# Three score banks, scores two steps ahead, and one expert bank in a fused attention and expert layer

## The diff under test

The score banks become three, one for each bank number of a head, so each bank is used once in a head. TensorE issues a head's scores two steps earlier than the maximum and the exponential that read them. Tanh comes one step after the transposes in place of the same step, and the multiply two steps after tanh as before; what hangs on them moves by one step. On VectorE the maximum now stands behind the multiply and ahead of all else in its step. The experts' two banks become one (`moebank`) while attention runs; from tile 61 on (`LATE_TILE`) up products alternate between two score banks and down products between `moebank` and the third. The offsets of an expert tile's parts become 1, 2, 3 or 2, 4, 5 steps while attention runs and 1, 4, 5 later. The folding of the weights at the start uses the one bank too.

```diff
-BEFORE_IN_BANK = [-1, 0, 0, 1]
+LAST_IN_BANK = [1, 3, 3, 4]
 SHARERS = [1, 3, 3, 4]
-T_LAG, STT_LAG = 7, 9
+SCORES_LAG, T_LAG, TANH_LAG, STT_LAG = -2, 7, 8, 10
-PV_AT = [16 * g + 25 for g in range(NG)]
-YT_AT = [16 * g + 27 for g in range(NG)]
+PV_AT = [16 * g + 26 for g in range(NG)]
+YT_AT = [16 * g + 28 for g in range(NG)]
+LATE_AT = STEPS * B + 4
-    TILE_AT.append([t0 + int(TILE_EVERY[u] * j) for j in range(TILES[u])])
-RELU_LAG = [2, 2, 1, 1, 1]
-DOWN_LAG = [5, 5, 4, 4, 4]
-KEEP_LAG = [7, 7, 5, 5, 5]
+    ats = []
+    for j in range(TILES[u]):
+        ats.append(t0 if not j else ats[0] + int(TILE_EVERY[u] * j) if ats[-1] < LATE_AT else ats[-1] + 2)
+    TILE_AT.append(ats)
+
+def lags(at, u):
+
+    return (1, 4, 5) if at >= LATE_AT else (2, 4, 5) if TILE_EVERY[u] > 5 else (1, 2, 3)
+
+RELU_AT, DOWN_AT, KEEP_AT = [[[at + lags(at, u)[k] for at in TILE_AT[u]] for u in range(len(UNITS))] for k in range(3)]
+LATE_TILE = sum(at < LATE_AT for ats in TILE_AT for at in ats)
...
-        sbank = ps("sbank", [P, 2, 512])
+        sbank = ps("sbank", [P, 3, 512])
-        upbank = ps("upbank", [P, 512])
-        dnbank = ps("dnbank", [P, 512])
+        moebank = ps("moebank", [P, 512])
+        def up_bank(n):
+
+            return sbank[:, n % 2, :] if n >= LATE_TILE else moebank[:, :]
+        def down_bank(n):
+
+            return (sbank[:, 2, :] if n % 2 and n >= LATE_TILE else moebank[:, :])[:, 0:C]
...
@@ ScalarE
-                    n, r = divmod(step - T_LAG - T_AT[c], NT)
+                    n, r = divmod(step - TANH_LAG - T_AT[c], NT)
                         tanh(n, c)
...
@@ VectorE: the maxima, moved up to stand right behind modulate
+                n, sub = divmod(step, NT)
+                for i in STEP_TILES[sub] if n < HEADS else []:
+                    w = P * (Q_ORDER[i] + 1)
+                    dve.wait_ge(s_scores, NT * n + SHARERS[i])
+                    v.tensor_reduce(nmax[:, n % ERING, i:i + 1],
+                                    sbank[:, Q_BANK[i], Q_COL[i]:Q_COL[i] + w], AX.X,
+                                    ALU.max, negate=True).then_inc(s_max, 1)
...
@@ TensorE
             def up(u, j):
-                if n:
-                    pe.wait_ge(s_mid, n)
+                if n < LATE_TILE:
+                    if n:
+                        pe.wait_ge(s_keep, n)
+                elif n < LATE_TILE + 2:
+                    pe.wait_ge(s_exp, NT * HEADS)
+                else:
+                    pe.wait_ge(s_mid, n - 1)
...
             def down(u, j):
                 pe.wait_ge(s_mid, n + 1)
-                if n:
+                if n == LATE_TILE:
                     pe.wait_ge(s_keep, n)
+                if n > LATE_TILE:
+                    pe.wait_ge(s_keep, n - 1)
...
+            def scores(n, i):
+                if i == 0 and h % GROUP == 0:
+                    pe.wait_ge(s_stack[h // GROUP], 144 * (b + 1))
+                if n and Q_COL[i] == 0:
+                    pe.wait_ge(s_exp, NT * (n - 1) + LAST_IN_BANK[i])
+                bank = sbank[:, Q_BANK[i], Q_COL[i]:Q_COL[i] + w]
...
-            for step in range(END):
-                n, sub = divmod(step, NT)
+            for step in range(SCORES_LAG, END):
+                n, sub = divmod(step - SCORES_LAG, NT)
                 for i in STEP_TILES[sub] if n < HEADS else []:
-                    if Q_COL[i] == 0 and BEFORE_IN_BANK[i] + NT * n > 0:
-                        pe.wait_ge(s_exp, BEFORE_IN_BANK[i] + NT * n)
-                    bank = sbank[:, (CHUNKS * n + Q_BANK[i]) % 2, Q_COL[i]:Q_COL[i] + w]
+                    scores(n, i)
```

More of the change, by code:

```diff
@@ L49 @@
 K_RUNS = [(0, 3), (3, 2), (5, 1)]
-T_LAG, STT_LAG = 7, 9
+SCORES_LAG, T_LAG, TANH_LAG, STT_LAG = -2, 7, 8, 10
 T_AT = [0, 1, 3]
-PV_AT = [16 * g + 25 for g in range(NG)]
-YT_AT = [16 * g + 27 for g in range(NG)]
-XT_AT, Q_AT, K_AT, V_AT = -31, -29, -27, -20
-YOT_AT, PROJ_AT, LN1_AT, POW1_AT, LN1B_AT = 77, 79, 80, 81, 83
-T1T_AT, H_AT, GATE_AT = 84, 86, 88
+PV_AT = [16 * g + 26 for g in range(NG)]
+YT_AT = [16 * g + 28 for g in range(NG)]
+XT_AT, Q_AT, K_AT, V_AT = -31, -29, -27, -19
+YOT_AT, PROJ_AT, LN1_AT, POW1_AT, LN1B_AT = 78, 80, 81, 82, 84
+T1T_AT, H_AT, GATE_AT = 85, 87, 89
 UNITS = [(0, 1), (2, 3), (4, 5), (6,), (7,)]
@@ L71 @@
 WROW = W1ROW + W2ROW
-ROUTE_AT = [STEPS * (bs[-1] + 1) + 26 for bs in UNITS]
+ROUTE_AT = [STEPS * (bs[-1] + 1) + 27 for bs in UNITS]
 CNT_AT = [r + 4 for r in ROUTE_AT]
@@ L92 @@
 for u in range(len(UNITS)):
-    g0 = max([TILE_AT[u][-1] + KEEP_LAG[u] + 4] + [g[-1] + 1 for g in GATHER_AT])
+    g0 = max([KEEP_AT[u][-1] + 4] + [g[-1] + 1 for g in GATHER_AT])
     for s in SCATTER_AT[u + 1:]:
@@ L137 @@
 SLOT_STORES = SLOT_LOADS
-KEPT_AT = [TILE_AT[u][j] + KEEP_LAG[u] for u in range(len(UNITS)) for j in range(TILES[u])]
+KEPT_AT = [at for ats in KEEP_AT for at in ats]
 WLOAD_AT = [[max([IDS_AT[u] + 2] + ([KEPT_AT[TILE0[u] + j - WBUF] + 1] if TILE0[u] + j >= WBUF else []))
@@ L151, in mod_place, with at_tiles @@
     return GROUP + j if n // GROUP % 2 and j < MRING - GROUP else j
-def at_tiles(step, lags):
-    return [(u, j) for u in range(len(UNITS)) for j in range(TILES[u]) if TILE_AT[u][j] + lags[u] == step]
+def at_tiles(step, table):
+    return [(u, j) for u in range(len(UNITS)) for j in range(TILES[u]) if table[u][j] == step]
 def at_batch(step, offset):
@@ L504, in _ @@
                     last = min(XG * (g + 1), TILES[u]) - 1
-                    if step == TILE_AT[u][last] + KEEP_LAG[u] + 1:
+                    if step == KEEP_AT[u][last] + 1:
                         n = last + 1 - XG * g
@@ L734, in _ @@
                     act.wait_ge(s_wiT, 1)
-                    a.activation(wiT[:, :], dnbank[:, 0:C], ACT.Copy).then_inc(s_wiT, 1)
+                    a.activation(wiT[:, :], moebank[:, 0:C], ACT.Copy).then_inc(s_wiT, 1)
                 for e in range(E):
@@ L740, in _ @@
                             act.wait_ge(s_fmul, e - 1)
-                        a.activation(w2T[:, e % 2, :], dnbank[:, :], ACT.Copy).then_inc(s_fturned, 1)
+                        a.activation(w2T[:, e % 2, :], moebank[:, :], ACT.Copy).then_inc(s_fturned, 1)
                 if step == C2_AT + 1:
                     act.wait_ge(s_fturn, E + 1)
-                    a.activation(b2T[:, :], dnbank[:, 0:E], ACT.Copy).then_inc(s_fturned, 1)
+                    a.activation(b2T[:, :], moebank[:, 0:E], ACT.Copy).then_inc(s_fturned, 1)
                 for b in at_batch(step, XT_AT):
@@ L771, in _ @@
                     a.activation(ering[:, n % ERING, P_OFF[q]:P_OFF[q] + w],
-                                 sbank[:, (CHUNKS * n + Q_BANK[i]) % 2, Q_COL[i]:Q_COL[i] + w], ACT.Exp,
+                                 sbank[:, Q_BANK[i], Q_COL[i]:Q_COL[i] + w], ACT.Exp,
                                  bias=nmax[:, n % ERING, i:i + 1],
@@ L882, in _ @@
                         modulate(n, c)
-                for u, j in at_tiles(step, KEEP_LAG):
+                n, sub = divmod(step, NT)
[5 more added lines that the diff above has]
+                                    ALU.max, negate=True).then_inc(s_max, 1)
+                for u, j in at_tiles(step, KEEP_AT):
                     n = TILE0[u] + j
@@ L889, in _ @@
                     v.tensor_tensor(yb[:, m % 2, j % XG, :], wt[:, n % WBUF, W1ROW + NC * C:WROW],
-                                    dnbank[:, C * (j % XG):C * (j % XG + 1)], ALU.subtract).then_inc(s_keep, 1)
-                for u, j in at_tiles(step, RELU_LAG):
+                                    down_bank(n), ALU.subtract).then_inc(s_keep, 1)
+                for u, j in at_tiles(step, RELU_AT):
                     n = TILE0[u] + j
@@ L895, in _ @@
                         dve.wait_ge(s_down, n - MIDRING + 1)
-                    v.tensor_tensor(mid[:, n % MIDRING, :, :], upbank[:, :].rearrange("p (c s) -> p c s", s=P),
+                    v.tensor_tensor(mid[:, n % MIDRING, :, :], up_bank(n).rearrange("p (c s) -> p c s", s=P),
                                     wt[:, n % WBUF, DM:DM + NC].unsqueeze(2).to_broadcast([P, NC, P]), ALU.min)\
@@ L903, in _ @@
                     dve.wait_ge(s_wgf, 1)
-                    v.tensor_copy(wgf[:, :], upbank[:, 0:E])
-                    v.tensor_tensor(bgf[:, :], upbank[:, E:2 * E], bg[:, :], ALU.add).then_inc(s_wgf, 1)
+                    v.tensor_copy(wgf[:, :], moebank[:, 0:E])
+                    v.tensor_tensor(bgf[:, :], moebank[:, E:2 * E], bg[:, :], ALU.add).then_inc(s_wgf, 1)
                 for e in range(E):
@@ L908, in _ @@
                         dve.wait_ge(s_fmul, e + 1)
-                        v.tensor_copy(w2f[:, NC * e:NC * (e + 1), :].rearrange("p c d -> p (c d)"), upbank[:, :])\
+                        v.tensor_copy(w2f[:, NC * e:NC * (e + 1), :].rearrange("p c d -> p (c d)"), moebank[:, :])\
                             .then_inc(s_folded, 1)
@@ L912, in _ @@
                     dve.wait_ge(s_fmul, E + 1)
```

(60 more changed lines are left out.)

## The program it belongs to

```python
att = einsum('bhqd,bhkd->bhqk', q, k) / sqrt(hd)          # causal mask
probs = softmax(att)
fire = sigmoid(softplus(steepness) * (probs - abs(threshold) * 0.1))
mod = probs * (fire + sigmoid(leak) * (1 - fire))
mod = mod / (sum(mod) + 1e-8)
y = einsum('bhqk,bhkd->bhqd', mod, v) @ W_proj + b_proj
x = layernorm(x + y)
h = x @ W_in + b_in
route = normalised top 2 of softmax(h @ W_gate + b_gate)   # of 8 experts
eout_e = relu(h @ W1_e + b1_e) @ W2_e + b2_e
x = layernorm(x + (sum_e route_e * eout_e) @ W_out + b_out)
```

## Where the time went without the edit

| what | value |
|---|---|
| median of 3 runs | 1002.58 us |
| the profiled execution's own time | 1000.48 us |
| its span | 998.4 us |
| PE (TensorE) busy | 708.7 us (71%) |
| DVE (VectorE) busy | 698.1 us (70%) |
| ACT (ScalarE) busy | 632.5 us (63%) |
| POOL (GpSimd) busy | 577.6 us (58%) |
| chain that ended last: PE, DVE, ACT, issue, POOL, DMA | 29%, 23%, 15%, 12%, 11%, 7% |

### One profiled run, no edit

How to read it: one execution, slowest core, us unless ns; L and a number is a source line. 1 busy time by engine, 2 the same in 40 slices (tenths; PEclk the granted TensorE clock), 3 DMA queues, 4 the chain that set the end, 5 groups by cost and what they waited for, 6 DMA issues and landing times.

```text
span 998.4 us, 18569 instructions
## 1 busy us (share of the span) xinstructions
PE 708.7 (71%) x5666; PEld 558.8 (56%) x5729; DVE 698.1 (70%) x1948; ACT 632.5 (63%) x1631; POOL 577.6 (58%) x787
## 2 busy tenths in 40 slices
PE   3477787677577678777776868777777787777670
PEld 1355555445454457665566556556566676676660
DVE  3287866786977677888687767887786986554441
ACT  3399868996689687867786858657775674200110
POOL 5257645764598574536784867547783675243503
PEclk9999897996779799997998989899998897998996
DMA  2812101100231234432544344333434564677761
GB/s 78 245 54 84 60 27 39 49 27 27 81 98 43 67 91 138 140 98 70 148 132 134 99 130 147 93 95 95 131 98 128 154 183 144 194 248 246 234 214 39
DMA packets 95448, 114.79 MB, mean 115 GB/s; under 512 B 11075, under 2 KB 62838, under 8 KB 95350
## 3 DMA queue, kind: packets, MB, share of 16 engines
q1 hardware_dynamic: 91254, 105.22, 35.5%
q0 software_dynamic: 4096, 8.40, 2.7%
HBM read 89.39 MB, written 24.71 MB: 114 GB/s over the span
## 4 chain that ended last, share of the span: by engine, by line
PE 29%; DVE 23%; ACT 15%; issue 12%; POOL 11%; DMA 7%; SPq 2%; ACTq 0%; POOLq 0%; DVEq 0%; PEldq 0%
ACT ering L771 7%; POOL ering L564 6%; DVE nmax L1022 6%; PE tbank L1078 5%; DVE modt L823 5%; PE upbank L1121 5%; PE dnbank L1131 5%; PE misc L1091 4%; ACT tring L695 3%; PE misc L1101 2%; POOL slot_in L627 2%; PE sbank L1146 2%; POOL w2f L637 2%; PE misc L1108 2%; DVE w2f L896 2%
## 5 line engine op out<-in xcount | busy, mean ns | idle before, releaser
L564 POOL TENSOR_TENSOR ering<-ering,rden 128x512 f32<-128x512 f32 (+3 forms) x512 | 358.0, 723 | 289.0 <-DVE rden L810 286.9
L771 ACT ACTIVATE ering<-sbank,nmax 128x512 f32<-128x512 f32 (+3 forms) x512 | 268.8, 530 | 98.9 <-DVE nmax L1022 93.9
L695 ACT ACTIVATE tring<-tbank,hb,hs 128x512 f32<-128x512 f32 (+1 forms) x384 | 265.0, 710 | 68.3 <-PE tbank L1078 64.8
L1022 DVE TENSOR_REDUCE nmax<-sbank 128x1 f32<-128x512 f32 (+3 forms) x512 | 236.7, 483 | 93.4 <-PE sbank L1148 91.9
L823 DVE SCALAR_TENSOR_TENSOR modt<-tring,ha,tbank 128x512 f32<-128x512 f32 (+1 forms) x384 | 249.4, 649 | 67.4 <-ACT tring L695 60.2
L1146 PE MATMUL sbank<-kstack,qstack 128*128 128x256 bf16 (+3 forms) x449 | 126.3, 313 | 150.1 <-ACT ering L771 134.4
L1078 PE MATMUL tbank<-ident,ering 128*128 128x128 f32 x1280 | 218.0, 295 | 15.5 <-POOL ering L564 9.3
L1078 PEld LDWEIGHTS tbank<-ident,ering 128*128 128x128 f32 x1280 | 156.1, 153 | 40.2 <-POOL ering L564 15.5
L1146 PEld LDWEIGHTS sbank<-kstack,qstack 128*128 128x128 bf16 x512 | 52.7, 103 | 203.9 <-ACT ering L771 165.9
L1121 PE MATMUL upbank<-xgT,wt 128*128 128x128 f32 x792 | 114.0, 290 | 19.4 <-DMA wt<-w_folded 13.9
L1131 PE MATMUL dnbank<-wt,w2f 128*128 128x128 f32 x792 | 116.4, 295 | 9.4 <-DVE yb L889 8.3
(11 more groups left out here) (158 smaller groups left out, 689.5 us busy)
## 6 DMA issues: line engine op xcount, KB each, us to landing
wt<-w_folded SPq DMA_DIRECT2D x99, 320.0 KB, 3.3
wt<-L_ffn_W_pack SPq DMA_DIRECT2D x99, 258.0 KB, 2.8
qstack<-q_scratch SPq DMA_DIRECT2D x192, 32.0 KB
xg<-slot_in SPq DMA_DIRECT2D x21, 256.0 KB, 3.1
slot_out<-yb SPq DMA_DIRECT2D x21, 256.0 KB, 4.1
q_scratch<-qpart SPq DMA_DIRECT2D x24, 128.0 KB
k_scratch<-kpart SPq DMA_DIRECT2D x24, 128.0 KB
kstack<-k_scratch SPq DMA_DIRECT2D x32, 96.0 KB
```

The source lines that it names most:

```text
L564: g.tensor_tensor(e, e, rden[:, n % ERING, i:i + 1].to_broadcast([P, w]), ALU.mult).then_inc(s_prob, 1)
L695: a.activation(tring[:, m % TRING, 0:w], tbank[:, c, 0:w], ACT.Tanh, bias=hb[:, n % H:n % H + 1], scale=hs[:, n % H:n % H + 1]).then_inc(s ...
L771: a.activation(ering[:, n % ERING, P_OFF[q]:P_OFF[q] + w], sbank[:, (CHUNKS * n + Q_BANK[i]) % 2, Q_COL[i]:Q_COL[i] + w], ACT.Exp, bias=nm ...
L1022: v.tensor_reduce(nmax[:, n % ERING, i:i + 1], sbank[:, (CHUNKS * n + Q_BANK[i]) % 2, Q_COL[i]:Q_COL[i] + w], AX.X, ALU.max, negate=True). ...
```

## Forecast, written ahead of the run

No engine was taken to bound the attention; the loop of waits through two score banks set the pace. 1002.6 us less 55 us in the attention and 3 us behind it gave 945 us, range 905 to 982 us.

## Measured

Slower: a run takes 1.3% more time than it did.

The changed kernel takes 1013.9 us, the median of 4 runs (1013.06 to 1017.45), against 1002.12 us before (the median of 4 runs): a ratio of 1.0131, with a 95% interval of 1.0105 to 1.0158. It is slower by 12 us by these medians and by 13 us by the ratio, where 945 us were forecast. The profiled execution has a span of 1010.9 us.

What follows compares the result with a forecast made beforehand.

Steps and rivals of the forecast that it cites:

- What sets the pace is the loop through the two score banks, all in one step: Attention: PE waits for ACT's exponential, ACT for DVE's maximum, DVE for PE's scores; PE's wait 89.0 us in 500.
- The sum's main term: Attention: 55 us gain, two thirds of 82 us of DVE's waits for scores, scaled from 52.6 us in 500 to 784.
- busy about 87%: Attention: DVE's predicted busy share after the 55 us gain, up from 81%.
- The exponential that frees a bank was issued two steps before PE needs it: Attention, three banks and scores two steps ahead: PE's wait for the exponential was to shrink; no separate size.
- The later tanh and multiply would give slack: Attention: tanh and multiply get one more step of slack, shrinking waits such as DVE's 36.6 us for tanh in 500.
- One expert bank should cost little: Experts during attention: one bank makes up, minimum, down and subtraction serial; little cost, a tile every three to five steps.
- The named way to the slow side: Experts in attention: PE waits for DVE's subtraction, delaying transposes and scores; no ring gain, 1021 us; slower by over 0.2%: 0.08.
- 3 us of gain behind the attention: Stage behind the attention: new banks alternate, but transfers and gathers limit, so only 3 us is gained.
- The 0.3 us a tile of the slow side: Expert tiles: assumed cost of PE's wait for DVE's subtraction, 0.3 us on each of 61 tiles.
- the start of the attention at 50 us: Attention assumed to last from about 50 to 834 us, 784 us, the length used to scale DVE's waits.

## Afterwards

### Why the prediction was wrong

**The main cause.** The change moved the scores up by two steps in TensorE's queue but gave them only one more bank. TensorE may only be as many steps ahead of ScalarE as the banks allow, and that fell from three (two for the last tile of a head) to two. All of TensorE's other work (transposes, products with the values, projections, experts) stands behind the scores in one queue and waits with them. With the scores one step ahead in place of two the kernel took 983.7 us, where the change takes 1013.9 and the kernel before 1002.1; with that same kernel's wait made stricter, so that TensorE again had two steps of lead in two banks of three, it took 1013.1 us: 29 us for the lead alone. TensorE's wait for the exponential from 200 to 700 us was 7.6 and 69.6 us in these two, and is 74.8 us in the change. The kernel before with nothing but its lead cut was not run, so that its loss of 12 us is this same lead is concluded from these kernels and not measured by itself.

**"What sets the pace is the loop through the two score banks, all in one step": this step failed.** The prediction read TensorE's 89.0 us of waiting for the exponential as a tight loop. In the kernel before, that wait was for an exponential two or three steps back: it is what TensorE does when it has run ahead as far as the banks let it. The size of the wait does not tell its cost: with a third bank and scores in their own step it fell to 1.6 us, and that kernel (988.7 us) was only 10 us faster than the one with two score banks and the same single expert bank (998.9 us), while TensorE waited there for the rescaled probabilities (34.3 us) and the experts' subtraction (30.5 us). The sum's main term, 55 us of gain from DVE's wait for scores, came from this reading. The wait did go (52.6 us to none), but DVE then waited elsewhere: for exponentials ahead of its reciprocal 34.8 us where it was 4.7, and for the experts' products 27.5 us where it had not waited. All its waits between 200 and 700 us were 102.5 us before and 114.1 us after, and DVE, which was to be busy about 87%, is busy 377.9 of these 500 us, 76%.

**"The exponential that frees a bank was issued two steps before PE needs it": true, and misread as a gain.** Two steps sounded like slack. Before, it had been three for two of the three uses of a head, and the prediction never counted the steps of before. The third bank with scores in their own step makes it four: 988.7 us. Two steps of look-ahead on top of that, with tanh and maximum as before, brought the wait to 100.8 us and the kernel to 1028.6 us, 40 us more.

**The later tanh and multiply would give slack: right, but only beside the early maximum.** With the two put back and the early maximum kept, the kernel took 1025.3 us, 11 more than the change; ScalarE's wait for the transposes was 61.5 us then and 27.4 us in the change. With the maximum last, the kernel took 1029.7 us with the later tanh and 1028.6 us without.

**The early maximum** was given no price. With it last and all else as changed the kernel took 1029.7 us, 16 more than the change. With tanh and multiply put back it gained nothing clear of noise (1025.3 against 1028.6 us). So these two parts together repair some of what the look-ahead costs, which is why the change as a whole loses 12 us and not 26. With the scores in their own step the early maximum alone cost 42 us (1030.3 against 988.7 us).

**"One expert bank should cost little": right.** Alone it gave 998.9 us, a ratio to before of 0.9981 (0.9955 to 1.0007). The named way to the slow side, TensorE waiting for DVE's subtraction at the tiles, gave a time near the measured one (1021 us) but is not what happened: that wait is 17.6 us from 200 to 700 us in the change, and 23.7 us in the kernel with scores one step ahead, which is 30 us faster. That the two times lie close is chance.

**3 us of gain behind the attention: too much.** From the start of the last exponential to the end it is 167.1 us, and was 167.7 us. The 0.3 us a tile of the slow side and the start of the attention at 50 us had no row either; the first exponential starts at 29.1 us in the kernel before, which would make the main term 56 and not 55 us.

What stays open: one step of look-ahead with early maximum and late tanh has a median 5 us below that of the third bank with scores in their own step, but the intervals overlap (0.9742 to 0.9836 and 0.9804 to 0.9897), and whether it is faster was not settled. Why the late tanh costs without a look-ahead (1061.9 us against 1030.3) is only suggested by the wait of the transposes for the multiply, 58.5 us there. With one step of look-ahead and the stricter wait the attention ended later than in the change (last exponential at 852.9 against 843.8 us) and the stage behind it was shorter, so the equal totals are partly chance; the 29 us between the two kernels that differ in the wait alone are not.

### What to carry to other kernels

Issuing work ahead in a queue that keeps its order spends buffers: k steps ahead with less than k steps' worth of new buffers shortens the lead of all that stands behind it. Count, in steps, how far back the thing lies that each wait asks for, before and after the change; a wait for something three steps back is a full ring and not a tight loop, and its size says little of its cost. And undo parts one at a time from both ends: the early maximum saved 16 us in the full change and cost 42 us beside the third bank with scores in their own step, so taking one part out of the change told the wrong story about the look-ahead.

### What was not expected

A whole-kernel time can hang on the waits for three banks with no engine busy for more than 79% of the stretch. DVE is busy 390.5 of 500 us (200 to 700 us) before, 377.9 in the change and 381.3 with one step of look-ahead, and the kernels take 1002, 1014 and 984 us; DVE's busy time does not order them. TensorE's is 370.6, 367.2 and 382.0 us: it is highest in the fastest kernel and lowest in the slowest, but it does not say what held the others back, and the trace of the kernel before lacks the records of some matmuls (5666 where the change has 5729). Its granted clock of 0.90, 0.92 and 0.90 doesn't order them either.
